# Layer 2 keeps count-weighted rows, and the last part normalises them after two products a tile

## The diff under test

In layer 2 the inverse counts go to a buffer `inv` of two chunks, so that the plane of counts is kept; the broadcast of chunk c waits, from the third on, until chunk c-2 has been scaled. In the first 17 window sums of layer 2 TensorE turns the counts into columns (three products of one row by one value each), which VectorE then raises to at least 1. In the first 25 steps VectorE multiplies `x_t` by max(count, 1) after the residual is added. The last part no longer scales the sums: with y = x*n + s*scale, where n is the guarded count, TensorE makes each tile by two accumulated products (with the identity, and with a diagonal of the scale), and eps is replaced by eps*n*n, since n cancels in the normalisation.

```diff
--- before.py
+++ after.py
@@ -147,7 +147,9 @@
             rows_turned, rows_staged, rows_out = sem("rows_turned"), sem("rows_staged"), sem("rows_out")
             cnt_out, cnt_in, inverted, inv_out = sem("cnt_out"), sem("cnt_in"), sem("inverted"), sem("inv_out")
             inv_in, scaled = each("inv_in", CHUNKS), sem("scaled")
+            residual, guarded = sem("residual_added"), sem("guard_made")
             cnt = sb("cnt", [P, NPAD // P], F32)
+            inv = sb("inv", [P, 2, CUTS[-1] - CUTS[-2]], F32)
 
         s_dram = t[f"s_dram{layer}"]
         plain_rows = d["x_rows"] if first else t["x1_rows"]
@@ -233,7 +235,9 @@
                 sp.dma_start(inv_cols, cnt[:]).then_inc(inv_out, 16)
                 sp.wait_ge(inv_out, 16)
                 for c in range(CHUNKS):
-                    sp.dma_start(t["sums"][:, 1, CUTS[c]:CUTS[c + 1]],
+                    if c >= 2:
+                        sp.wait_ge(scaled, c - 1)
+                    sp.dma_start(inv[:, c % 2, 0:CUTS[c + 1] - CUTS[c]],
                                  inv_row[:, CUTS[c]:CUTS[c + 1]].to_broadcast([P, CUTS[c + 1] - CUTS[c]])
                                  ).then_inc(inv_in[c], 16)
 
@@ -479,6 +483,10 @@
                     for i in range(2):
                         ins = nc.tensor.matmul(sum_ps[:, :, 1, 0:WIN], t["ones_b"][:],
                                                halves[:, :, i, :, 1], start=i == 0, stop=i == 1)
+                elif isinstance(g, int):
+                    for w in range(3 * (SLOTS * g + j), min(3 * (SLOTS * g + j) + 3, NPAD // P)):
+                        ins = nc.tensor.matmul(sum_ps[:, 0, 1, w:w + 1], t["sums"][0:1, 1, w * P:(w + 1) * P],
+                                               t["ones"][0:1, :], start=True, stop=True)
                 ins.then_inc(s_sum[j], 1)
 
             def one(b, k):
@@ -618,7 +626,6 @@
 
                 nc.vector.memset(t["ones"][:], 1.0)
                 nc.vector.memset(t["ones_b"][:], 1.0)
-                nc.vector.memset(t["ln_eps"][:], LN_EPS)
                 v.wait_ge(dsts_in, 16)
                 after(nc.vector.tensor_tensor(below, dst_i[:, 0:ECOLS], dst_i[:, 1:ECOLS + 1], ALU.is_gt))
                 nc.vector.tensor_reduce(bad[:], below, AX.X, ALU.add).then_inc(flagged, 1)
@@ -678,8 +685,8 @@
                 for c in range(CHUNKS):
                     cols = slice(CUTS[c], CUTS[c + 1])
                     v.wait_ge(inv_in[c], 16)
-                    nc.vector.tensor_tensor(t["sums"][:, 0, cols], t["sums"][:, 0, cols], t["sums"][:, 1, cols],
-                                            ALU.mult).then_inc(scaled, 1)
+                    nc.vector.tensor_tensor(t["sums"][:, 0, cols], t["sums"][:, 0, cols],
+                                            inv[:, c % 2, 0:CUTS[c + 1] - CUTS[c]], ALU.mult).then_inc(scaled, 1)
                     v.wait_ge(scaled, c + 1)
                     nc.vector.scalar_tensor_tensor(t["x1_t"][:, cols], t["sums"][:, 0, cols], t["bn_scale"][:, 0:1],
                                                    t["x1_t"][:, cols], ALU.mult, ALU.add).then_inc(x_ready, 1)
@@ -776,6 +783,9 @@
                 if four_back:
                     done(v, s_added, four_back[0], four_back[2], 1)
                     add_up(four_back[0], four_back[2], 0, sum_at)
+                    if not first and isinstance(b, int) and SLOTS * k + j == 24:
+                        nc.vector.tensor_scalar(t["guard"][:], sum_ps[:, 0, 1, 0:NPAD // P], 1.0, None, ALU.max
+                                                ).then_inc(guarded, 1)
                     add_up(four_back[0], four_back[2], 1, sum_at)
                 if one_back:
 
@@ -799,7 +809,15 @@
 
                     cols = slice(step * F2, (step + 1) * F2)
                     nc.vector.scalar_tensor_tensor(t["x_t"][:, cols], t["x1_t"][:, cols], t["bn_shift"][:, 1:2],
-                                                   t["x_t"][:, cols], ALU.add, ALU.add)
+                                                   t["x_t"][:, cols], ALU.add, ALU.add).then_inc(residual, 1)
+                    v.wait_ge(residual, step + 1)
+                    nc.vector.scalar_tensor_tensor(t["x_t"][:, cols], t["sums"][:, 1, cols], 1.0,
+                                                   t["x_t"][:, cols], ALU.max, ALU.mult)
+                if not first and isinstance(b, int) and live(0) and step == 26:
+                    v.wait_ge(guarded, 1)
+                    nc.vector.scalar_tensor_tensor(t["guard"][:], t["guard"][:], LN_EPS, t["guard"][:],
+                                                   ALU.mult, ALU.mult)
+                    nc.vector.tensor_scalar(t["diag"][:], t["ident"][:], t["bn_scale"][:, 1:2], None, ALU.mult)
 
             def base_loaded(k, turn):
                 if isinstance(turn, int):
@@ -855,8 +873,8 @@
         dev = sb("ln_dev", [P, len(quads), QUAD])
         offset = sb("ln_offset", [P, len(quads), QUAD])
         y_out = sb("y_out", [P, RING, QUAD, F])
-        scaled, summed, turned, counted, gathered = (sem(n) for n in (
-            "sums_scaled", "y_summed", "y_turned", "y_counted", "y_gathered"))
+        turned, counted, gathered, guarded = (sem(n) for n in (
+            "y_turned", "y_counted", "y_gathered", "ln_guarded"))
         rooted, inverted, offset_done, normed = (sem(n) for n in ("ln_rooted", "ln_inverted", "ln_offset", "y_normed"))
         stored = [sem(f"stored{r}") for r in range(RING)]
         block = ctx.enter_context(nc.Block())
@@ -878,23 +896,17 @@
         @block.tensor
         def _(pe):
             for c, quad in enumerate(quads):
-                pe.wait_ge(summed, cut_of(quad[-1] * P) + 1)
                 if c >= RING:
                     pe.wait_ge(normed, c - RING + 1)
                 for i, w in enumerate(quad):
-                    ins = nc.tensor.transpose(y_ps[:, c % RING, i, :], t["x_t"][:, w * P:(w + 1) * P], t["ident"][:])
+                    nc.tensor.matmul(y_ps[:, c % RING, i, :], t["x_t"][:, w * P:(w + 1) * P], t["ident"][:],
+                                     start=True, stop=False)
+                    ins = nc.tensor.matmul(y_ps[:, c % RING, i, :], t["sums"][:, 0, w * P:(w + 1) * P], t["diag"][:],
+                                           start=False, stop=True)
                 ins.then_inc(turned, 1)
 
         @block.vector
         def _(v):
-            def node_sums(c):
-                cols = slice(CUTS[c], CUTS[c + 1])
-                nc.vector.tensor_tensor(t["sums"][:, 0, cols], t["sums"][:, 0, cols], t["sums"][:, 1, cols], ALU.mult
-                                        ).then_inc(scaled, 1)
-                v.wait_ge(scaled, c + 1)
-                nc.vector.scalar_tensor_tensor(t["x_t"][:, cols], t["sums"][:, 0, cols], t["bn_scale"][:, 1:2],
-                                               t["x_t"][:, cols], ALU.mult, ALU.add).then_inc(summed, 1)
-
             def statistics(c):
                 v.wait_ge(turned, c + 1)
                 n = len(quads[c])
@@ -906,6 +918,12 @@
                     ins = nc.vector.bn_aggr(mean_var[:, c, i, :], stats[:, c, i, :])
                 ins.then_inc(gathered, 1)
 
+            def guard(c):
+                n = len(quads[c])
+                v.wait_ge(gathered, c + 1)
+                nc.vector.tensor_tensor(dev[:, c, 0:n], mean_var[:, c, 0:n, 1],
+                                        t["guard"][:, QUAD * c:QUAD * c + n], ALU.add).then_inc(guarded, 1)
+
             def offsets(c):
                 n = len(quads[c])
                 v.wait_ge(rooted, c + 1)
@@ -914,23 +932,19 @@
                 nc.vector.scalar_tensor_tensor(offset[:, c, 0:n], mean_var[:, c, 0:n, 0], -1.0, dev[:, c, 0:n],
                                                ALU.mult, ALU.mult).then_inc(offset_done, 1)
 
-            summed_to = 0
             for c in range(len(quads)):
-                while summed_to <= min(cut_of(quads[c][-1] * P) + 1, CHUNKS - 1):
-                    node_sums(summed_to)
-                    summed_to += 1
                 statistics(c)
                 if c:
                     offsets(c - 1)
+                guard(c)
             offsets(len(quads) - 1)
 
         @block.scalar
         def _(act):
             def root(c):
                 n = len(quads[c])
-                act.wait_ge(gathered, c + 1)
-                nc.scalar.activation(dev[:, c, 0:n], mean_var[:, c, 0:n, 1], ACT.Sqrt, bias=t["ln_eps"][:]
-                                     ).then_inc(rooted, 1)
+                act.wait_ge(guarded, c + 1)
+                nc.scalar.activation(dev[:, c, 0:n], dev[:, c, 0:n], ACT.Sqrt).then_inc(rooted, 1)
 
             def normalise(c):
                 act.wait_ge(offset_done, c + 1)
@@ -969,7 +983,8 @@
             "ident": sb("ident", [P, P], F32),
             "lane": sb("lane", [P, WIN], F32),
             "part": sb("part", [P, PAIRS], F32),
-            "ln_eps": sb("ln_eps", [P, 1], F32),
+            "diag": sb("diag", [P, P], F32),
```

(1 more changed line is left out.)

## What the kernel has to compute

```python
def cgconv(x, src, dst, edge_attr, Wf, bf, Ws, bs, gamma, beta, rmean, rvar):
    z = concatenate([x[dst], x[src], edge_attr], axis=-1)          # 128 + 128 + 64
    msg = sigmoid(z @ Wf + bf) * softplus(z @ Ws + bs)
    summed = segment_sum(msg, dst, num_segments=n)
    cnt = segment_sum(ones, dst, num_segments=n)
    out = summed / maximum(cnt, 1.0)[:, None]
    out = (out - rmean) * rsqrt(rvar + 1e-5) * gamma + beta
    return out + x

y = cgconv(x, ..., layer 1 weights)
y = cgconv(y, ..., layer 2 weights)
return layernorm(x + y, eps=1e-5)      # (v - mean) / sqrt(var + eps), by rows
```

## Where the time went without the edit

| what | value |
|---|---|
| time, median of 3 runs | 2116.86 us (2115.11 to 2119.25) |
| profiled execution, its own time | 2116.74 us |
| its span | 2115.0 us |
| busy VectorE / ScalarE / TensorE / GpSimd | 81% / 76% / 75% / 72% |
| L348 GpSimd indirect gathers, 1512 (layers 1 and 2) | 962 ns each, 476.1 us idle before them, 453.1 us of it "issue" |
| L801 VectorE, layer 2, 25 times, 128x256 | 477 ns each, 1084.3 to 1210.2 us |
| layer 2: first gather, last gather | 1069.78 us, 2059.39 us |
| last part: first pass of VectorE, last end of ScalarE | 2074.24 us, 2110.63 us |
| TensorE's granted clock, 2074 to 2111 us | 0.50 of full (1.2 GHz) |
| TensorE's granted clock, 1600 to 1700 us | 0.90 of full on average |

### One profiled run, no edit

How to read it: one execution, slowest core, us unless ns; L and a number is a source line. 1 busy time by engine, 2 the same in 40 slices (tenths; PEclk the granted TensorE clock), 3 DMA queues, 4 the chain that set the end, 5 groups by cost and what they waited for, 6 DMA issues and landing times. The chain is left out here.

```text
span 2115.0 us, 35712 instructions
## 1 busy us (share of the span) xinstructions
PE 1580.3 (75%) x8321; PEld 1307.5 (62%) x8321; DVE 1711.4 (81%) x3570; ACT 1616.4 (76%) x3692; POOL 1518.8 (72%) x1589
## 2 busy tenths in 40 slices
PE   7777778767777687777487787777777777877773
PEld 6666666656666566666376666666666666666552
DVE  5899878888888788888648998778887887878877
ACT  5799878778777787788467898777777777877784
POOL 6677777777777777777267777777777777777770
PEclk9999989999999998999799999899999998998995
DMA  8455555555555555555475555555555555555552
GB/s 288 139 163 162 162 156 160 158 154 155 159 160 155 155 156 153 156 164 155 137 235 155 157 173 156 159 161 154 155 156 164 156 154 153 166 156 156 155 144 62
DMA packets 161846, 337.04 MB, mean 159 GB/s; under 512 B 58866, under 2 KB 85610, under 8 KB 161671
## 3 DMA queue, kind: packets, MB, share of 16 engines
q0 software_dynamic: 74496, 202.13, 32.1%
q1 hardware_dynamic: 85654, 131.58, 20.8%
q10 hardware_dynamic: 1522, 1.72, 0.3%
HBM read 315.49 MB, written 19.81 MB: 159 GB/s over the span
## 5 line engine op out<-in xcount | busy, mean ns | idle before, releaser
L348 POOL DMA_INDIRECT pre<-s_rows,ends x1512 | 1455.0, 962 | 476.1 <-issue 453.1
L462 PE MATMUL pre_ps<-rhs,lhs 128*128 128x256 f32 x3136 | 868.7, 423 | 445.6 <-DVE lhs L712 444.5
L462 PEld LDWEIGHTS pre_ps<-rhs,lhs 128*128 128x128 f32 x3136 | 616.1, 207 | 656.6 <-DVE lhs L712 445.1
L732 DVE TENSOR_TENSOR pre<-pre_ps,pre 128x1024 f32<-128x1024 f32 x378 | 460.9, 1219 | 139.0 <-DMA pre<-s_rows,ends 138.8
L553 ACT ACTIVATE logs<-pre 128x512 f32<-128x512 f32 x392 | 246.8, 630 | 320.4 <-DVE pre L732 283.7
L475 PEld LDWEIGHTS sum_ps<-hot,msg 128*128 128x128 f32 x3136 | 450.2, 207 | 52.8 <-issue 15.9
L475 PE MATMUL sum_ps<-hot,msg 128*128 128x64 f32 x3136 | 426.0, 283 | 23.1 <-DVE sums L752 23.1
L712 DVE TENSOR_SCALAR lhs<-lhs,base_f,part 64x256 f32<-64x256 int32 x784 | 341.6, 436 | 51.4 <-issue 42.1
L547 ACT COPY rhs<-dst_ps 64x256 f32<-64x256 f32 x792 | 290.1, 366 | 80.1 <-PE dst_ps L449 42.5
L752 DVE TENSOR_TENSOR sums<-sums,sum_ps 128x128 f32 (+1 forms) x784 | 199.8, 255 | 114.9 <-PE sum_ps L480 22.7
L743 DVE TENSOR_TENSOR msg<-soft_ps,logs 128x512 f32<-128x512 f32 x392 | 271.0, 691 | 13.4
(11 more groups left out here) (88 smaller groups left out, 574.2 us busy)
## 6 DMA issues: line engine op xcount, KB each, us to landing
lhs<-dge_and_destination_cols SPq DMA_DIRECT2D x196, 512.0 KB, 3.7
pre<-s_rows,ends POOLq DMA_INDIRECT x1512
s_rows<-logs SPq DMA_DIRECT2D x8, 512.0 KB, 12.8
s_rows<-x_t SPq DMA_DIRECT2D x7, 512.0 KB, 11.8
s_rows<-msg SPq DMA_DIRECT2D x6, 512.0 KB, 7.1
x_rows<-pre SPq DMA_DIRECT2D x12, 256.0 KB, 4.5
out<-y_out SPq DMA_DIRECT2D x12, 256.0 KB, 2.3
ends<-edge_ends SPq DMA_DIRECT2D x100, 16.0 KB
```

What stands on the lines that cost most here:

```text
L348: nc.gpsimd.indirect_dma_start(pre[:, slot(k, j), i, 0:width], None, rows, bass.IndirectOffsetOnAxis(ap=ends[:, k, j * TILES + i, 0:1], ax ...
L462: ins = nc.tensor.matmul(pre_ps[:, j % 2, i, :], lhs[:, j // 2, edges], rhs[:, j, i // 2, :], start=True, stop=not plain(b, k, j))
L732: nc.vector.tensor_tensor(rows, pre_ps[:, j % 2], rows, ALU.add).then_inc(s_pre[j], 1)
```

## Forecast, written ahead of the run

VectorE was taken to pace the last part, GpSimd's gather issue to carry the late start of layer 2 to the end. Last part -11, start +6, loop +3 gave -2 us: 2115.0 us, range 2106 to 2123 us.

## On the chip

New time over old: 1.0041, so close to no change.

The changed kernel took 2124.2 us (median of 10 runs, 2120.4 to 2129.0) against 2115.4 us of the kernel before (11 runs, 2113.9 to 2119.3). The ratio is 1.0041, 95% interval 1.0031 to 1.0051: slower by about 8.7 us, outside the forecast range.

What follows compares the result with a forecast made beforehand.

Steps and rivals of the forecast that it cites:

- the rank-one products fit into TensorE's idle time: Loop of layer 2: the products that turn counts into columns fit TensorE's idle time; no loss in the sum.
- 7 us of slack in the ring: Loop of layer 2: the ring of seven slots lets GpSimd run ahead, estimated to absorb 7 us of VectorE's some 13.
- VectorE's second pass: 3 us in the sum: Loop of layer 2: 25 steps get a 0.48 us pass, some 13 us; 3 us hidden in plain steps; loss 3.
- The later start: 6 us: Start of layer 2: fifth broadcast waits until about 1051 us, queue 10 us later, first gather about 6 later; loss 6.
- The last part: 11 us: After the loop: VectorE loses passes, about 15 us; thirteen quads at 1.7 us after a 2 us start; gain 11.
- The strongest way to a slower kernel: Layer 2: queue's 10 us reach the first gather whole, VectorE's 13 us find 6 us slack: 2123 us; slower chance 0.25.

## Review

### Why the prediction was wrong

The prediction said 2115 us, next to no change: the last part gains 11 us, the start of layer 2 loses 6, the loop loses 3. The kernel took 2124.2 us against 2115.4. The traces of the two kernels give 7.2 us gained in the last part, 4.0 lost at the start and 12.7 lost in the loop; everything ahead of layer 2 was 0.95 us shorter.

**The main cause.** The ring of seven gather slots runs dry just after the first seven steps of layer 2, the "plain" ones, in which TensorE turns the gathered node rows and multiplies them itself. GpSimd, whose issue of gathers at 1.25 us each sets the time of the whole layer, then waits 10.7 us for slots (0 us before), and never makes it up. The largest reason in the loop, and the largest miss of the prediction, is the count products on TensorE, priced at nothing: left out of the changed kernel, they gave back 7.8 us (ratio to the kernel before 1.0004 instead of 1.0041) and brought the waits down to 3.1 us, and put alone into the kernel before, they cost 5.9 us (1.0029, interval 1.0019 to 1.0040). With the sync queue not held at the start of the layer, 7.6 us came back, as much within the 3 us to which such differences are good, but 6 us of that were in the sum.

**The step that failed: "the rank-one products fit into TensorE's idle time".** They were priced at nothing, and there is much idle time on the whole: TensorE is busy 75% of the span, and 19.3 us of 27 in a stretch of later steps. But the layer has steps of two kinds. In a later step TensorE waits about 1.1 us for VectorE, and products there cost less: with all of them moved behind the plain steps, the kernel's ratio fell from 1.0041 to 1.0018, against 1.0004 without them. The 3 us between the last two are at the edge of the noise, and in the trace 1.8 of 2.8 us come from a stretch at half clock before the first moved product, so how near to free they are is not shown. In a plain step TensorE and VectorE take turns. VectorE waits for TensorE's transposes (1.6 us in a step of the kernel before, 3.7 us in a step of the changed kernel that had a stretch at half clock), TensorE 1.55 us for VectorE's sums. Three products (six instructions, 0.8 us busy) moved the next product from 1.51 to 2.40 us behind the window sum. A plain step at full clock went from 7.1 to 8.0 us. TensorE had idle time there too, but in the wrong place of the chain.

**The slack: "7 us of slack in the ring".** It was an estimate with no row behind it. In the kernel before, the softplus of the fifth step ends at 1122.38 + 0.69 = 1123.07 us, GpSimd answers 0.8 us after such an end (1133.23 + 0.69 to 1134.71 in the changed kernel), and the gather that needs the slot starts at 1069.78 + 44 x 1.25 = 1124.8 us. That leaves 0.9 us. The sixth step is the tightest: its softplus ends at 1128.47 us, its gather starts at 1129.87 us, and 0.6 us are left. A stretch at half clock just before, which cost 1.7 us, is already counted in both. So losses in the plain steps show almost whole, as the 5.6 us of waits with the products alone in the kernel before do.

**VectorE's second pass: 3 us in the sum.** It cost more: without the pass the changed kernel gave back 4.9 us. The size of the pass was nearly right (0.425 us each, 0.48 forecast, 25 times; 25 x 0.48 is 12 us, where the prediction wrote 13), and right was that it hides in the plain steps; the wrong slack made it too cheap. Without it the waits after 1145 us are gone, while two of about 3 us remain before.

**The later start: 6 us.** Mechanism right, size in part off. The sync queue was held 6.8 us (the loads behind the broadcasts start at 1048.08 instead of 1041.32, in a layer that began 0.95 us sooner, so 7.7 us), not 10, because the chunks landed sooner: the third was scaled by 1047.7 us, where 1051 was assumed. The first gather lost 4.0 us of that. Some of the queue's time was indeed waiting, as forecast. All broadcasts issued at once gave back 7.6 us, so in the runs the held queue costs more than the 4.0 us at the first gather; where the rest comes from stays open. In the trace of the changed kernel the loop's first step also falls 2.8 us further behind the gathers, but that goes with the clock rather than with the queue. In the four kernels with a held queue the first step lay 13.3, 14.8, 16.3 and 16.3 us behind the first gather, and in the last products of the table TensorE had spent 0, 3.4, 6.8 and 6.8 us at half clock.

**The last part: 11 us.** It was 7.2 in the traces; with nothing left but the last part, the runs gave 9 us (interval 6 to 12). The sum took eight products at the price of eight transposes. A transpose of float32 is one instruction, a float32 product two: 49 instructions became 196. At half clock a quad of eight products would take 16 x 0.215 = 3.4 us, 12 quads 41 us, and the last part would by this estimate have been slower than before, where ScalarE ended 36.4 us after VectorE's first pass. TensorE did take 3.8 us to release the first quad (2090.03 to 2093.82). But its clock rose from 0.50 to 1.00 of full (1.2 to 2.4 GHz) between 2094 and 2096 us, and the quads then came every 1.79 us, where 1.7 was forecast. That 1.7 came out nearly right is luck: it was the price of eight transposes at half clock, and twice the instructions ran at twice the clock. TensorE, not VectorE, then set the pace. The start of 3.8 us instead of 2 and the 0.09 us a quad make 3.0 of the 3.8 us missed. Why the clock rose is not shown: in this part TensorE no longer waited between quads, as it had before, and it also ran products where it had run transposes; no run separates the two. The page "FP8 and Floating Point Precision" of the Trainium skill, in its TensorE Precision Notes, counts four passes for a true float32 product. This trace agrees for a product of 256 columns: its two instructions start 0.43 us before the next product's at full clock (1119.20 to 1119.63), and an estimate from the page's four passes, at one column a cycle, is 4 x 256 / 2.4 GHz = 0.427 us. The page "TensorE: Matmul & The Clock Gate" of the Trainium skill says in Part 1 that the half clock is the default and that activity releases it. The last part agrees: 0.50 when TensorE started at 2090 us after 2.8 us of idle time, 1.00 after some 5 us without a pause.

**The strongest way to a slower kernel**, given with 2123 us, named the right place, the ring's slack used up, but with only part of the cause: 10 us of the queue and VectorE's pass. The products were not in it, and the queue's delay at the first gather was 4.0 us, so that its 2123 us lies near the 2124.2 measured by luck.

What stays open: the last part is worth 9 us by the runs' ratio (0.9957) and 7 us by the traces, which its interval (6 to 12 us) allows; and the loop without any of the three costs still read 991.5 us against 989.6, though no gather waited. The held queue and VectorE's pass were each only taken away, never put alone into the kernel before, so what each costs by itself is not shown.

### What to carry to other kernels

Idle time of an engine is worth something only where it stands: read it in the step the new work falls in, and there ask who waits for this engine next. A producer that sets the pace hides a consumer's extra work only as far as the ring is ahead at its tightest step, so find that step (the end of the consumer, plus the producer's answer, against the producer's next start) and not the mean. And count a float32 product as two instructions where a transpose is one (98 products had 196 here, 49 transposes 49).

### What the runs showed of the hardware

TensorE's clock falls in the middle of busy steps. Windows of the changed kernel in two plain steps and in the stretch between them (stretch, length, then busy us and instructions of PE, PEld, DVE, ACT, POOL, the granted clock of TensorE, DMA share, GB/s), and one of the kernel with the products moved:

```profile
1115.00:1119.00 4.00, 4.00 (x13) 3.07 (x13) 2.38 (x6) 2.91 (x8) 3.08 (x4) 0.57 0.37 108
1125.00:1129.00 4.00, 4.00 (x13) 3.23 (x12) 1.84 (x5) 2.63 (x7) 3.07 (x4) 0.57 0.23 66
1119.00:1123.00 4.00, 2.45 (x16) 2.02 (x14) 1.64 (x4) 0.00 (x0) 3.09 (x4) 1.00 0.39 111
```

```profile
1112.00:1118.00 6.00, 6.00 (x19) 4.92 (x19) 3.68 (x8) 3.94 (x9) 4.48 (x6) 0.50 0.46 140
```

The two spells of the changed kernel began 2.2 and 2.7 us after TensorE had waited 1.55 us for VectorE, the one of the last window 0.1 us after a wait of 2.0 us. A spell cost its step 1.7 us: the steps last 9.7 us with one and 8.0 without in the kernels that have the products there, 8.8 (1113.58 to 1122.38) and 7.1 us in those that have none. The long spell of the last window cost 3.3 us.

Between the fourth plain step and the first step after the plain ones, the traces of the four kernels with products in the plain steps show 6.8 us at half clock each. Of the other four the kernel before shows 3.4, two show none, and the one with the products moved shows 6.8. So the products may bring on part of their own cost, but one trace of each kernel does not show it, and 6.8 us also came without them.

Such spells move the loop against the gathers. Over the eight traces the first softplus of layer 2 ends 26.2 us after the first gather with no half clock between the two, 27.1 to 27.7 us with 3.4 us of it, 28.6 us with 6.8 and 29.6 to 29.7 us with 10.2, whether the sync queue was held or not. A few microseconds between two single traces may be no more than that.

A product of a single row with a single column is not small: six such instructions took 0.76 us at full clock (1123.64 to 1124.40), 0.127 us each, about what one instruction of a 128x64 product takes (eight in 1.00 us, 1122.64 to 1123.64).
